# Attention stage: two projection items finished inside the core, transfers interleaved, a dense burst between k and q, global core in triples

### What does this kernel compute?

```python
def sdpa(q, k, v, mask):
    scores = jnp.einsum('bhqd,bhkd->bhqk', q, k) / np.sqrt(HD).astype(np.float32)
    scores = jnp.where(mask, scores, jnp.float32(-1e+30))
    probs = jax.nn.softmax(scores, axis=-1)
    return jnp.einsum('bhqk,bhkd->bhqd', probs, v)
...
q, k = (rope(q, BASE), rope(k, BASE))
q, k = (qk_norm(q), qk_norm(k))
...
x = x + global_latent_attn(rmsnorm(x, norm1_w), g_wq, g_kv_down, g_k_up, g_v_up, g_wo)
x = x + local_gqa_attn(rmsnorm(x, norm2_w), l_wq, l_wk, l_wv, l_wo)
```

### What was edited?

- Projection: items 0 to 2 are finished before the core, items 3 and 4 after VectorE has copied the values; their high parts are made by ScalarE behind the first two exponentials. PE, ACT and DVE take the steps in another order, and scratch tiles are moved.
- SyncE stores items 0 and 1 before it fetches k, fetches the first q chunk right after, and waits for a store only where its data are fetched.
- `dense`: the 16 unused matmuls, now in both attentions, after all rotations, three split items and the landing of k, ahead of the wait for q.
- Global core: three score matmuls, in three PSUM banks, and one exponential of 128 x 1536; there are 96 of them in place of 144. The causal mask is added by a bf16 matmul ahead of the score matmul (64 of them) in place of VectorE's multiplication. The output matmul shares the accumulators' banks.

The core of the diff:

```diff
+    c[:, K_LATE:K_LATE + 128] = np.where(p[None] > p[:, None], MASKED, 0.0)
...
+        spare = [osb[1][:, h, :] for h in range(4)] + [o_rows[1], den_rows[1]]
+        rot = [work[:, CH * n:CH * n + CH] for n in range(3)] + spare[0:2]
         rot2 = work[:, CH * 5:CH * 6]
-        rtm = [work[:, CH * n:CH * n + CH] for n in (6, 11)]
+        rtm = spare[2:4]
         rsq = [work[:, CH * n:CH * n + CH] for n in (7, 8)]
-        rgs = [work[:, CH * n:CH * n + CH] for n in (9, 10)]
+        rgs = spare[4:6]
...
             pool_parts(pool, 0)
+            pool_parts(pool, 1)
...
+
+            def stored(i):
+                j = NIT * n + i
                 sp.wait_ge(parts_out[j % 3], sent(j))
...
-
+                if b == 0:
+                    stored(0)
                 if n == 1 and b == 0:
                     sp.wait_ge(pads, PADS)
...
-
+                stored(c + 1)
...
             send(0)
+            send(1)
             fetch_k(0)
-            for i in range(1, NIT):
-                send(i)
-                fetch_q(i - 1)
-                if i == 2:
-                    fetch_k(1)
+            fetch_q(0)
+            send(2)
+            send(3)
+            fetch_q(1)
+            send(4)
+            fetch_k(1)
+            fetch_q(2)
+            fetch_q(3)
...
-            for i in range(NIT):
-                mean_square(i)
-                if i + 2 < NIT:
-                    project(i + 2)
-                if 1 <= i <= 3:
-                    values_in(third * (i - 1), third * i)
+            mean_square(0)
+            project(2)
+            mean_square(1)
+            project(3)
+            values_in(0, third)
+            project(4)
+            values_in(third, 2 * third)
+            mean_square(2)
+            values_in(2 * third, 3 * third)
+            mean_square(3)
+            mean_square(4)
...
+            guesses(0)
+            guesses(1)
+            high_part(act, n, 0)
+            high_part(act, n, 1)
+            squares(2)
+            guesses(2)
+            squares(3)
+            guesses(3)
+            squares(4)
+            high_part(act, n, 2)
+            guesses(4)
...
-            for i in range(NIT):
-                if i + 2 < NIT:
-                    rotate(i + 2)
-                finish(i)
+            finish(0)
+            finish(1)
+            rotate(2)
+            rotate(3)
+            rotate(4)
+            finish(2)
...
             ins.then_inc(v_copied, 1)
+            finish(3)
+            finish(4)
...
+        def dense(pe, n):
+
+            pe.wait_ge(rot_ready, NIT * (n + 1))
+            pe.wait_ge(parts_ready, NIT * n + 3)
+            pe.wait_ge(k_in[0], 64 * (n + 1))
+            for k in range(16):
+                pe.matmul(bank[k % 4][:, :], band_b[:, :], spread(ident_b[:, :], 1, 4), start=True, stop=True)
+
...
+            def scores(m):
+                if m == 1:
+                    pe.wait_ge(v_copied, 1)
+                if m >= 2:
+                    pe.wait_ge(exp_done, m - 1)
+                late = []
+                for s in range(3 * m, 3 * m + 3):
+                    o, kt = U[s // 4]
+                    if kt == TL[o][2] - 1:
+                        late.append(s)
+                        pe.matmul(bank[s % 6].rearrange("p (h q) -> p h q", h=4), late_b[:, :],
+                                  spread(ident_b[:, :], 1, 4), start=True, stop=False)
+                for s in range(3 * m, 3 * m + 3):
+                    kv, (o, kt) = s % 4, U[s // 4]
+                    b, t, _ = TL[o]
+                    if kv == 0 and kt == 0 and o % per_chunk[0] == 0:
+                        if t == 0:
+                            pe.wait_ge(k_in[b], 64)
+                        pe.wait_ge(q_in[o // per_chunk[0]], 64)
+                    r, q0 = slice(32 * kv, 32 * kv + 32), 128 * t
+                    ins = pe.matmul(bank[s % 6].rearrange("p (h q) -> p h q", h=4),
+                                    k_rows[0][r, b, 128 * kt:128 * kt + 128], q_rows[r, b, :, q0:q0 + 128],
+                                    start=s not in late, stop=True)
+                ins.then_inc(scores_ready, 1)
...
+            def values(u):
+                o, kt = U[u]
+                b, t, nk = TL[o]
+                pe.wait_ge(exp_done, triple_of(4 * u + 3) + 1)
+                if u == 0:
+                    pe.wait_ge(normed9, NIT)
+                if kt == 0 and o >= 2:
+                    pe.wait_ge(osb_ready, o - 1)
+                    if o - 2 in wo_after:
+                        pe.wait_ge(resid_ready, NCH * 2 + wo_after.index(o - 2) + 1)
+                for kv in range(KVH):
+                    ins = pe.matmul(bank[6 + o % 2][32 * kv:32 * kv + 32, :], vt[0][:, NQT * b + kt, kv, :],
+                                    ring(4 * u + kv, 1), start=(kt == 0), stop=(kt == nk - 1))
+                ins.then_inc(pv_done, 1)
...
+            dense(pe, 0)
+            scores(0)
+            scores(1)
+            u = 0
+            for m in range(1, NTR + 1):
+                if m + 1 < NTR:
+                    scores(m + 1)
+                while u < len(U) and triple_of(4 * u + 3) == m - 1:
+                    values(u)
+                    if u in done_at:
+                        outputs(done_at[u])
+                    u += 1
+            outputs(NCH - 1)
...
+        def act_global(act):
+            for m in range(NTR):
+                act.wait_ge(scores_ready, m + 1)
+                if m >= 4:
+                    act.wait_ge(pv_done, (3 * m - 10) // 4 + 1)
+                b = 3 * (m % 2)
+                act.activation(ring(3 * m, 3).rearrange("p (k c) -> p k c", k=3), banks[:, b:b + 3, :],
+                               ACT.Exp, scale=HD ** -0.5).then_inc(exp_done, 1)
+                if m < 2:
+                    high_part(act, 0, 3 + m)
...
-                if u == 0:
-                    if n == 1 and hp == 0:
-                        for k in range(16):
-                            pe.matmul(bank[k % 4][:, :], band_b[:, :], spread(ident_b[:, :], 1, 4), start=True, stop=True)
-                    pe.wait_ge(parts_ready, NIT * (n + 1))
-                else:
-                    pe.wait_ge(exp_done, 2 * (base_u[n] + u) + hp - 1)
+                if u > 0:
+                    pe.wait_ge(exp_done, NTR + 2 * u + hp - 1)
...
+            dense(pe, 1)
             scores(0, 0)
             scores(0, 1)
-            for u in range(len(U) + D_OUT):
...
+        def act_local(act):
+            n, U = 1, units(1)
             for u in range(len(U)):
                 w = span_of(n, U[u][0])[1]
                 for hp in range(2):
                     s = 2 * u + hp
-                    act.wait_ge(scores_ready, 2 * base_u[n] + s + 1)
+                    act.wait_ge(scores_ready, NTR + s + 1)
...
-                    act.activation(p, two[hp][:, :, 0:4 * w], ACT.Exp, scale=HD ** -0.5).then_inc(exp_done, 1)
+                    act.activation(p, banks[:, 2 * hp:2 * hp + 2, 0:4 * w], ACT.Exp, scale=HD ** -0.5).then_inc(exp_done, 1)
+                    if u == 0:
+                        high_part(act, 1, 3 + hp)
...
+            sum_at = {u + d_sum(n, c): c for u, c in done_at.items()}
+            for u in range(len(U) + D_SUM + 1):
                 if u - D_COPY in E:
+                    if E[u - D_COPY] == per_chunk[n]:
+                        dve.wait_ge(parts_ready, NIT * (n + 1))
                     copy_out(u - D_COPY, E[u - D_COPY])
-                if n == 0 and u < len(U) and u in E:
-                    for hp in range(2):
-                        dve.wait_ge(exp_done, 2 * u + hp + 1)
-                        v = probs[(2 * u + hp) % RING].rearrange("p (k h q) -> p k h q", k=2, h=4)
-                        dve.tensor_tensor(v, v, causal, MUL).then_inc(masked, 1)
                 for part in range(4):
                     if u - D_NORM - part in done_at:
                         weigh(done_at[u - D_NORM - part], part)
-                if u - D_SUM in done_at:
-                    residual(done_at[u - D_SUM])
+                if u in sum_at:
+                    residual(sum_at[u])
```

More of the change, by code:

```diff
@@ L48 @@
 K_MRE, K_MIM, K_LROW, K_JROW, K_SEL = 1, 2, 3, 36, 68
-K_MEAN, K_HEAD, K_ID, K_CAUS, K_BAND, K_MAGIC, K_N = 72, 200, 328, 456, 584, 712, 745
+K_MEAN, K_HEAD, K_ID, K_CAUS, K_BAND, K_MAGIC, K_LATE, K_N = 72, 200, 328, 456, 584, 712, 745, 873
 P_TOP, P_MAGIC, P_LAST, P_EXPONENT, P_ONE, P_Q, P_TURN, P_QUARTER, P_SIN, P_HALF_SIN, P_RE, P_IM = range(12)
@@ L189, in build @@
                and name != "m1_w2"}
-        two = [stack.enter_context(nc.psum_tensor(f"banks{i}", [128, 2, CH], f32)) for i in range(4)]
-        bank = [two[i // 2][:, i % 2, :] for i in range(8)]
+        banks = stack.enter_context(nc.psum_tensor("banks", [128, 8, CH], f32))
+        bank = [banks[:, i, :] for i in range(8)]
         eps = sb("eps", [128, 3])
@@ L196, in build @@
         sb2_sum = sb("sb2_sum", [128, 1])
```

(129 more changed lines are left out.)

### What does the profiler show before the change?

One profiled execution on the slowest core, in us unless ns is written; L12 is line 12 of the kernel. 1 busy time (PEld: TensorE's weight loads), 2 busy tenths in 40 slices (PEclk: granted clock), 3 DMA queues, 4 the chain that ended last, 5 costly groups with the idle time before them and its releaser, 6 DMA issues.

```text
span 780.0 us, 11945 instructions
## 1 busy us (share of the span) xinstructions
PE 615.0 (79%) x4588; PEld 335.5 (43%) x4588; DVE 493.3 (63%) x959; ACT 407.4 (52%) x562; POOL 118.1 (15%) x131
## 2 busy tenths in 40 slices
PE   3978996799999997848999899637699856059890
PEld 1436784446888872222222222113333225047770
DVE  8999999865878777684523743166715646005765
ACT  4720112554777778258999899722466615013340
POOL 0100000840000003030000000011200000733654
PEclk9988998999999998877999999967699956569995
DMA  5008003000000006045200000000562000262531
GB/s 189 0 3 157 15 5 123 0 0 1 1 0 1 1 2 264 0 161 189 82 1 1 29 28 1 18 11 11 178 203 68 28 28 0 71 215 66 173 105 34
DMA packets 32635, 48.04 MB, mean 62 GB/s; under 512 B 13628, under 2 KB 18748, under 8 KB 31772
## 3 DMA queue, kind: packets, MB, share of 16 engines
q1 hardware_dynamic: 28948, 36.39, 14.7%
q0 software_dynamic: 3632, 10.90, 4.2%
HBM read 34.74 MB, written 10.34 MB: 58 GB/s over the span
## 4 chain that ended last, share of the span: by engine, by line
PE 51%; DVE 25%; issue 7%; ACT 7%; DMA 4%; POOL 3%; SPq 3%; POOLq 0%; ACTq 0%; DVEq 0%
PE banks L1342 7%; PE banks L1323 6%; ACT work L1375 4%; PE banks L1505 4%; PE banks L239 4%; PE banks L240 4%; PE banks L241 4%; DVE work L311 3%; PE banks L1515 3%; PE banks L1319 2%; DVE work L310 2%; PE banks L809 2%; POOL x_sorted L1594 2%; PE banks L840 2%; SPq L1124 2%
## 5 line engine op out<-in xcount | busy, mean ns | idle before, releaser
L1375 ACT ACTIVATE work<-banks 128x1024 f32<-128x1024 f32 (+2 forms) x192 | 173.4, 952 | 35.2 <-PE banks L1323 34.0
L1323 PE MATMUL banks<-half 32*128 32x512 f32 (+2 forms) x384 | 89.5, 490 | 14.6 <-POOL half L1068 6.7
L1342 PE MATMUL banks<-work,arena 128*32 128x512 f32 (+2 forms) x768 | 97.2, 579 | 2.6 <-DVE work L1412 2.1
L1323 PEld LDWEIGHTS banks<-half 32*128 32x128 f32 x384 | 35.7, 186 | 110.8 <-ACT work L1375 83.4
L1412 DVE TENSOR_TENSOR work<-work,cst 128x1024 f32<-128x1024 f32 x32 | 38.2, 1222 | 65.5 <-ACT work L1375 65.5
L926 ACT ACTIVATE arena<-banks,w_m_b 128x512 f32<-128x512 f32 x64 | 44.1, 689 | 29.5 <-PE banks L241 29.5
L989 DVE TENSOR_TENSOR arena<-arena,banks 128x512 f32<-128x512 f32 x64 | 43.9, 688 | 18.9 <-ACT arena L926 18.5
L1385 DVE COPY arena<-banks 128x512 f32<-128x512 f32 (+2 forms) x40 | 23.3, 584 | 47.4 <-PE banks L1342 47.4
L239 PE MATMUL banks<-half 128*128 128x512 f32 x128 | 52.3, 408 | 1.3 <-DVE half L902 1.3
L240 PE MATMUL banks<-half 128*128 128x512 f32 x128 | 49.9, 390 | 0.0
L241 PE MATMUL banks<-half 128*128 128x512 f32 x128 | 49.9, 390 | 0.0
(11 more groups left out here) (273 smaller groups left out, 1191.9 us busy)
## 6 DMA issues: line engine op xcount, KB each, us to landing
half<-q_parts SPq DMA_DIRECT2D x32, 256.0 KB, 3.9
q_parts<-half SPq DMA_DIRECT2D x16, 256.0 KB, 4.2
arena<-arena SPq DMA_DIRECT2D x64, 64.0 KB, 2.1
arena<-in_rope SPq DMA_DIRECT2D x2, 1536.0 KB, 8.2
half<-k_parts SPq DMA_DIRECT2D x16, 128.0 KB, 2.9
x_sorted<-in_empty SPq DMA_DIRECT2D x1, 1950.0 KB, 14.0
arena<-x_sorted SPq DMA_DIRECT2D x15, 130.0 KB, 3.8
w_m_w<-in_m_w SPq DMA_DIRECT2D x1, 1280.0 KB, 5.5
```

The costliest lines, as they stand in the source:

```text
L1323: ins = pe.matmul(bank[kv][:, 0:4 * w].rearrange("p (h q) -> p h q", h=4), k_rows[n][r, b, k0:k0 + 128], q_rows[r, b, :, q0:q0 + w], start ...
L1342: ins = pe.matmul(bank[4 + o % 2][32 * kv:32 * kv + 32, 0:4 * w], vt[n][:, tile, kv, :], p[:, kv % 2 * CH:kv % 2 * CH + 4 * w], start=(kt ...
L1375: act.activation(p, two[hp][:, :, 0:4 * w], ACT.Exp, scale=HD ** -0.5).then_inc(exp_done, 1)
```

### How long did it take before?

| | |
|---|---|
| median of 3 runs | 784.84 us (782.79 to 785.94) |
| the profiled execution, its time | 781.83 us |
| the profiled execution, its span | 780.0 us |
| TensorE (PE) busy | 615.0 us, 79% |
| VectorE (DVE) busy | 493.3 us, 63% |
| ScalarE (ACT) busy | 407.4 us, 52% |
| GpSimd (POOL) busy | 118.1 us, 15% |
| first and last exponential of the two cores start at | 351.6 and 620.4 us |
| TensorE's granted clock, 345 to 360 us | 0.50 of full speed |
| the same, 365 to 500 us | 1.00 |
| the same, 560 to 567 us | 0.60 |

### What did the forecast say?

TensorE was taken to become the global core's limit, in place of ScalarE. Global core -9.5, local core's start -6.5 and global core's start -2 summed to -18 us, giving 767 us, range 757 to 777.

### Faster or slower?

The edit cost 4.3% of the run time.

The changed kernel takes 818.38 us (median of 4 runs, 816.13 to 820.90) against 785.02 us before: ratio 1.043, 95% interval 1.0384 to 1.0476. It is slower by 33 us. The profiled execution has a span of 814.5 us against 780.0.

A forecast was written before the change was run, and what follows sets the result against it.

The forecast's parts named there:

- Local core and everything after it stay as they are: Local core to kernel end: claimed unchanged in time, so it added nothing to the -18 us sum.
- ScalarE's two late splits hide in its slack: Local core: claimed ScalarE's two late splits cost no time; no size of its own given.
- The strongest rival: Global core: triple's score matmuls take 0.75 us, masks 0.38, core 172 us, kernel near 799 us; slower overall given 0.04.
- Global core, -9.5 us: Global core, first exponential to last usable result: 139 to 140 us with TensorE as limit, against 149.6 before.
- at most 1.38: Global core: one triple exponential on ScalarE costs at most 1.38 us, 96 of them at most 132 us.
- the burst was to replace the 0.50 clock of the first units: Start of the global core: the new burst replaces the first units' 0.50 clock; part of about 2 us gained.
- Start of the global core, -2 us: Before the global core: despite the new burst, less work on the path gains about 2 us.
- two finishes, a mean square and a split leave the path: Before the global core: these steps no longer precede it, giving about 2 us gain despite the new burst.
- Start of the local core, -6.5 us: Before the local core: burst runs while q is fetched, two items less ahead; first exponential about 6.5 us earlier.

### Why was the prediction wrong?

**Main cause.** The kernel became 33 us slower because TensorE's granted clock fell to 0.50 right after the start of the local core and stayed there to its end. The core took 90.95 us in place of 53.82, with TensorE counted busy 10.00 of 10 us in every such stretch from 570 to 650 us. Three small edits to the few microseconds around the core's start each gave the clock and the time back: eight unused matmuls between the first scores (784.29 us, one run), the two late splits done by ScalarE ahead of the first exponential (783.49 us), and a burst of 12 in place of 16 matmuls (783.63 us), all against 818.38 us.

**The step that failed.** The prediction said "Local core and everything after it stay as they are". It took the local core's rate as fixed and put its change at nothing; it measured +37.1 us, as the same instructions ran at either clock level. A second step failed with it, "ScalarE's two late splits hide in its slack". In the local core each of the two splits (0.62 us) delayed ScalarE's next exponential, and TensorE waited 0.33 us for it, twice.

The old order had a burst, full-rate scores, and values soon after the clock's rise. The new order starts the burst behind two mean squares, and the clock rose 3.4 us into it where it had risen after 5.0, and it puts the two splits between the first exponentials. Neither of the two was enough alone. With the same two waits added to the kernel before, the clock stayed at 1.00 (784.61 us, one run); with the new burst and the splits moved ahead it stayed as well. Both together brought the first values to 6.4 us after the rise, and the clock fell 0.4 us later. With 5.6 us (burst of 12; old kernel with waits) and 6.0 us (splits moved ahead) it held. With eight unused matmuls ahead of the values it held too, although the values came 6.9 us after the rise, so it is not the delay alone but what TensorE does in it. That this stretch decides is an account that fits these profiles and foretold the shorter burst's result; which property of the work the chip goes by was not settled.

**The strongest rival was also the wrong one.** It had the score matmuls of a triple not overlapping, for 799 us. They do overlap: three took 0.50 us, as two did. The Trainium skill, "TensorEngine Tiling (Array Packing)", section "Key Properties", says that different tiles can load weights and multiply in parallel; the trace agrees, with that 0.50 us.

**Global core, -9.5 us: nearly right, the total in part by luck.** The forecast was for the stretch from the first exponential to the last usable result: 139 to 140 us in place of 149.6 (which is 9.6 to 10.6 less, not the "9 to 10" of the text). It took 141.6 us, a gain of 8.0. Another 1.7 us, which was not forecast, came between there and the local projection, and the two together make 9.7 us. A triple cost 1.37 to 1.40 us, against the "at most 1.38" that was forecast. One step here missed: the burst was to replace the 0.50 clock of the first units. It did so in part. Before, the clock was 0.50 for the core's first 9.2 us; after, it was 1.00 at the first exponential, 0.50 from 360.8 to 364.3 us, and 1.00 again.

**Start of the global core, -2 us: wrong, it was +5.6.** The step was that two finishes, a mean square and a split leave the path. The finishes and splits of items 3 and 4 did leave it, but their mean squares did not. TensorE's program has the mean squares of items 3 and 4 ahead of the burst (2.09 and 2.08 us at the low clock), ScalarE's has the root of item 3 ahead of the split of item 2, and the burst of 4.94 us comes on top. The projection also slowed. VectorE now finishes two items before it rotates the others, so TensorE waited 4.48 us for a rotation; its clock between 330 and 350 us was 0.67 to 0.68, where it had been 1.00 in the first half of that stretch and 0.51 in the second; and the last q projection took 3.57 us where it took 1.88. These delays are read from the trace; no run took them away one by one.

**Start of the local core, -6.5 us: wrong, it was +1.4.** The prediction read the old row, where q landed last and the burst began right after it, and moved the burst ahead of that landing. In the new order q's transfers were over by 553 us (the DMA share is 0.00 in the microsecond from there) and q was no longer last. The burst waited for the third item's split (until 558.7) and for the last mean square (558.5), and began 32.6 us after the projection's start, against 30.4 before. This too is read from the trace alone.

With the clock repaired, the gain of 9.7 us in and behind the global core is used up by these two later starts, and the kernel is level with before: with the splits moved ahead the ratio to the time before is 0.9982 (0.9956 to 1.0008), and in that run's profile the starts are later by 9.7 and 1.4 us. With the whole local half in the old order it is 0.9967 (0.9939 to 0.9995).

### What carries over to other kernels?

Where a stage is bound by TensorE, ask of a change ahead of it which clock the stage will start with and whether its own work keeps it; read the granted clock in stretches of a microsecond over the hand-over, not the busy share, which was 100% at both levels. A burst of unused matmuls worked here only together with what follows it: its place, the first waits and the first dense matmuls have to be judged as one. Taking work off a path needs a look at each engine's program order, since a step that is not needed yet still delays everything written behind it.

### What did the runs show of the hardware that was not expected?

Past its first units the local core kept whichever clock it had, unless it stalled. At 1.00 it ran to its end at 1.00. At 0.50 it was busy without a break, 10.00 of 10 us for some 80 us in the changed kernel, and did not rise. In the run whose late splits were moved back by three units a single stall of 2.45 us, about 28 us into the core, had the same effect: 30.00 of 30 us busy at 0.50 afterwards. The global core did win the clock back: in all six profiled executions with the new global half the clock fell after the burst, in the core's first units, and was at 1.00 again by 369 us; in the changed kernel it was 0.50 from 360.8 to 364.3 us. Why the one core's work raised the clock and the other's did not stays open. The Trainium skill, "TensorE: Matmul & The Clock Gate", section "What's actually happening", says that the throttled state is the default and that activity releases it. The burst's rows agree (it raised the clock each time); the local core's rows do not, with TensorE counted busy for some 80 us at 0.50, and here the measurement decides.

A shorter burst can keep a clock that a longer one loses: 12 matmuls gave 783.63 us where 16 gave 818.38.

The time from the global projection's first matmul to the first exponential varied from 46.6 to 50.6 us over six profiled executions with the same code up to there, while the kernel before took 40.96 us and so did its copy with two waits added. Why it varies stays open.
